# First-layer energies from rounded high and low parts on two row halves of the array, with a ring of 23 places

**Trace summary.** The page is one execution under the profiler, slowest core; times in us unless marked ns, Lnnn a source line. Parts: engine busy times, 40 slices in busy tenths (PEclk is TensorE's granted clock), DMA queues, the critical chain, the costliest instruction groups (busy, mean ns, idle before and its releaser), DMA issues.

```text
span 576.7 us, 8794 instructions; the slowest of 8 cores (573.1 to 576.7 us)
## 1 busy us (share of the span) xinstructions
PE 551.7 (96%) x3562; PEld 335.7 (58%) x3562; DVE 398.7 (69%) x538; ACT 379.4 (66%) x551; POOL 156.2 (27%) x87
## 2 busy tenths in 40 slices
PE   4999999999999999999899899999999899989996
PEld 2564333333333333333589777777888688868885
DVE  3577876777777777752887698966666877864334
ACT  3654937575757575778775455457888778874652
POOL 0763000101010101011585158664666300000000
PEclk9999999999999999999999999999999999998999
DMA  8300000000000000000000000000100011102000
GB/s 228 123 1 2 1 1 1 1 2 2 1 2 1 2 1 1 1 4 1 2 0 1 1 1 0 0 1 1 20 0 1 0 38 37 38 0 56 0 1 36
DMA packets 4346, 8.80 MB, mean 15 GB/s; under 512 B 1234, under 2 KB 1490, under 8 KB 4306
## 3 DMA queue, kind: packets, MB, share of 16 engines
q1 hardware_dynamic: 4306, 8.24, 5.2%
HBM read 6.10 MB, written 2.11 MB: 14 GB/s over the span
## 4 chain that ended last, share of the span: by engine, by line
PE 89%; DVE 7%; issue 1%; DMA 1%; ACT 1%; SPq 0%; DVEq 0%
PE ps L770 30%; PE ps L578 19%; PE ps L558 19%; PE ps L756 5%; PE ps L505 4%; PE ps L669 4%; PE ps L721 3%; DMA xs<-x_in 1%; PE ps L703 1%; PE ps L678 1%; DVE first_neg L1283 1%; PE ps L608 1%; DVE plo L1374 1%; DVE ring_halves L1173 1%; DVE xs L1277 1%
## 5 line engine op out<-in xcount | busy, mean ns | idle before, releaser
L558 PE MATMUL ps<-k0s,q0s 64*64 64x512 f32 x1024 | 132.5, 594 | 1.6 <-DVE ring_halves L1173 1.1
L1374 DVE TENSOR_TENSOR plo<-prob,phi 128x1024 fp32r<-128x1024 f32 x64 | 90.0, 1406 | 34.0 <-ACT prob L1031 34.0
L1022 ACT ACTIVATE phi<-ps 128x1024 fp32r<-128x1024 f32 x64 | 65.7, 1027 | 63.6 <-PE ps L756 63.3
L1135 POOL TENSOR_TENSOR att<-att,prob 128x1024 f32<-128x1024 f32 x30 | 74.0, 2468 | 39.7 <-DVE plo L1374 39.4
L1289 DVE TENSOR_REDUCE unit_neg<-ps 128x1 f32<-128x1024 f32 x48 | 58.7, 1224 | 37.6 <-PE ps L669 37.2
L558 PEld LDWEIGHTS ps<-k0s,q0s 64*64 64x64 f32 x1024 | 37.6, 133 | 71.6 <-issue 62.2
L770 PE MATMUL ps<-phi,v_low 128*128 128x512 f32 x256 | 70.6, 402 | 4.1 <-DVE att L1436 1.9
L770 PE MATMUL ps<-phi,v_high 128*128 128x512 f32 x256 | 69.7, 396 | 0.0
L1031 ACT ACTIVATE prob<-ps 128x1024 f32<-128x1024 f32 x64 | 65.3, 1020 | 0.0
L1173 DVE TENSOR_SCALAR_CACHE_REDUCE ring_values<-ps 128x1024 f32<-128x1024 f32 x40 | 49.0, 1224 | 21.9 <-PE ps L558 21.6
L770 PEld LDWEIGHTS ps<-phi,v_low 128*128 128x128 f32 x256 | 48.6, 191 | 16.6 <-ACT phi L1022 4.8
(11 more groups left out here) (143 smaller groups left out, 829.2 us busy)
## 6 DMA issues: line engine op xcount, KB each, us to landing
xs<-x_in SPq DMA_DIRECT2D x8, 512.0 KB, 10.4
y_out<-xs SPq DMA_DIRECT2D x8, 256.0 KB, 2.8
att<-z_dram SPq DMA_DIRECT2D x4, 256.0 KB, 4.5
att<-w_parts SPq DMA_DIRECT2D x1, 384.0 KB, 12.3
att<-w_parts SPq DMA_DIRECT2D x1, 256.0 KB, 5.0
wo0s<-w_o SPq DMA_DIRECT2D x1, 128.0 KB, 11.9
ident<-identity SPq DMA_DIRECT2D x1, 64.0 KB, 7.8
z_dram<-rzg SPq DMA_DIRECT2D x4, 2.0 KB, 3.7
```

Of the source, the lines that this page charges most:

```text
L558: last = mm(dst[h:h + D0, j, :], q0[half, t * P + h:t * P + h + D0], k0[half, cols(n)], start=True, stop=True)
L1022: nc.scalar.activation(phi[:, u % SLOTS, :].rearrange("p (k n) -> p k n", k=2), banks, ACT.Exp).then_inc(s1_hi, 1)
L1135: nc.gpsimd.tensor_tensor(zacc(n), zacc(n), prob[:, u % SLOTS, :], ALU.add).then_inc(s1_sum, 1)
L1374: nc.vector.tensor_tensor(plo[:, u % SLOTS, :], prob[:, u % SLOTS, :], phi[:, u % SLOTS, :].bitcast(F32), ALU.subtract).then_inc(s1_lo, 1)
```

**Timings so far.**

| | us |
|---|---|
| median of 3 runs | 578.3 (578.22 to 578.72) |
| profiled execution | 578.47, span of its slowest core 576.7 |
| TensorE busy | 551.7 (96% of the span) |
| VectorE busy | 398.7 (69%) |
| ScalarE busy | 379.4 (66%) |
| GpSimd busy | 156.2 (27%) |

**Reference program.**

```python
# x: (4, 256, 64, 64) float32; one image is 256 channels x 4096 positions
def layer0(x):                       # 64 query, key and value channels
    q, k, v = Wq x + bq, Wk x + bk, Wv x + bv            # each 64 x 4096
    energy = einsum('bcn,bcm->bnm', q, k)                # 4096 x 4096
    att = softmax(energy.reshape(b, hw * hw))            # ONE softmax over the whole matrix
    out = einsum('bcm,bmn->bcn', v, att)
    return gamma * (Wo out + bo) + x
def layer1(x):                       # 32 query and key channels, 256 value channels
    energy = einsum('bdi,bdj->bij', q, k)
    attention = softmax(energy, axis=-1)                 # by rows
    return gamma * einsum('bcj,bij->bci', v, attention) + x
y = layer1(layer0(x))
```

**Modification.** Queries and keys are kept as a rounded high part and a rounded low part (`q0_hi`, `q0_lo`, `ks`, `k0_lo`). ScalarE writes the high parts, VectorE the low parts. The keys' parts are written on partitions 0 to 63 and copied to 64 to 127 by DMA, one copy for each part and chunk, issued after the input loads. A block's energies are three float32r products (high by high, high by low, low by high) for each of its two query tiles: tile 0 on array rows 0 to 63, tile 1 on rows 64 to 127, each 128 columns wide and into its own bank. The low keys take the memory of four ring places: the ring has 23 places and the lead is 20 blocks. Three output projections stand two blocks later.

```diff
--- before.py
+++ after.py
@@ -50,11 +50,11 @@
 
 
 IN_VALUES, IN_LOW, IN_HALF, IN_PROB, IN_WEIGHTS = range(5)
-VALUES_PLACES = 8
+VALUES_PLACES = 4
 LOW_PLACES = 6
 HALVES_PLACES = 2 * XBUF
 PLACES = ([(IN_VALUES, s) for s in range(VALUES_PLACES)] + [(IN_LOW, s) for s in range(LOW_PLACES)]
-          + [(IN_HALF, s) for s in range(6)] + [(IN_PROB, s) for s in range(SLOTS)]
+          + [(IN_HALF, s) for s in (1, 2, 3, 0, 4, 5)] + [(IN_PROB, s) for s in range(SLOTS)]
           + [(IN_HALF, s) for s in range(6, HALVES_PLACES)] + [(IN_WEIGHTS, 0)])
 RING = len(PLACES)
 E_AHEAD = RING - 3
@@ -76,7 +76,7 @@
 SHARES_AT = BLOCKS - 12
 TURN_MAX_BEHIND = 2
 FOLD_AT = 2 * P
-WO_AT = {BLOCKS - 21: 3, BLOCKS - 19: 4, BLOCKS - 15: 5, BLOCKS - 10: 6, BLOCKS - 8: 0, BLOCKS - 6: 1, BLOCKS - 1: 2}
+WO_AT = {BLOCKS - 19: 3, BLOCKS - 17: 4, BLOCKS - 13: 5, BLOCKS - 10: 6, BLOCKS - 8: 0, BLOCKS - 6: 1, BLOCKS - 1: 2}
 SUM_AT_BLOCK = BLOCKS - 3
 WO_ORDER = list(WO_AT.values()) + [NC - 1]
 WO_BANK = {3: 4, 4: 6, 5: 4, 6: 6, 0: 0, 1: 4, 2: 6, NC - 1: 2}
@@ -200,11 +200,8 @@
 
         xs = sb("xs", [P, NC, CT, BANK], F32)
 
-        with nc.sbuf_tensor("q0s", [P, N], F32) as q0:
-            pass
         qs = sb("qs", [P, N], F32R)
-        with nc.sbuf_tensor("k0s", [P, N], F32) as k0:
-            pass
+        q0_hi, q0_lo = qs[:, 0:N // 2], qs[:, N // 2:N]
         ks = sb("ks", [P, N], F32R)
         prob = sb("prob", [P, SLOTS, WIDE], F32)
 
@@ -283,9 +280,10 @@
         v0 = v0s[:, 0:NT * D0].rearrange("p (t m) -> p t m", t=NT)
         ring_low = v0s[:, NT * D0:2 * N].rearrange("p (s n) -> p s n", s=LOW_PLACES)
 
-        with nc.sbuf_tensor("ring_values", [P, VALUES_PLACES, WIDE], F32) as ring_values:
+        with nc.sbuf_tensor("ring_values", [P, 2 * VALUES_PLACES, WIDE], F32) as ring_values:
             pass
         v_high = sb("v_high", [P, NT * C], F32R)
+        k0_lo = v_high[:, 0:N]
         v1_halves = [v[:, :].rearrange("p (t h c) -> p t h c", t=NT // 2, h=2) for v in (v_low, v_high)]
 
         def v1(t, count=1):
@@ -302,7 +300,7 @@
 
             kind, index = PLACES[i % RING]
             if kind == IN_VALUES:
-                return ring_values[:, index, :]
+                return ring_values[:, VALUES_PLACES + index, :]
             if kind == IN_LOW:
                 return ring_low[:, index, :]
             if kind == IN_HALF:
@@ -340,6 +338,8 @@
         p0_qk = sem("p0_qk")
         p0_q = sem("p0_q")
         p0_k = sem("p0_k")
+        p0_khi = sem("p0_khi")
+        k_doubled = [sem(f"k_doubled{n}") for n in range(NC)]
         p0_v = sem("p0_v")
         p0_vhi = sem("p0_vhi")
         p0_vlo = sem("p0_vlo")
@@ -430,6 +430,10 @@
                 return x1_pool, X1_ON_POOL.index(n) + 1
             return x1_dve, X1_ON_DVE.index(n) + 1
 
+        def queries(a, j, n):
+
+            return a[j * D0:(j + 1) * D0, 2 * n * P:2 * (n + 1) * P].rearrange("p (u m) -> p u m", m=P)
+
         def cols(n):
             return slice(n * BANK, (n + 1) * BANK)
 
@@ -456,6 +460,13 @@
             sp.dma_start(w1raw, weights[:, W0:W0 + W1]).then_inc(w1_loaded, 16)
             sp.dma_start(wo0s[:], wo0).then_inc(wo_loaded, 16)
 
+            for n in range(NC):
+
+                sp.wait_ge(p0_khi, n + 1)
+                sp.dma_start(ks[D0:P, cols(n)].bitcast(F32), ks[0:D0, cols(n)].bitcast(F32)).then_inc(k_doubled[n], 16)
+                sp.wait_ge(p0_k, n + 1)
+                sp.dma_start(k0_lo[D0:P, cols(n)].bitcast(F32), k0_lo[0:D0, cols(n)].bitcast(F32)).then_inc(k_doubled[n], 16)
+
 
             sp.wait_ge(consts_set, 1)
             sp.wait_ge(s0_energy, BLOCKS)
@@ -545,18 +556,19 @@
                 n, u = divmod(i, U0)
                 if i < U0 and i % 2 == 0:
 
-                    pe.wait_ge(p0_q, i // 2 + 1)
                     pe.wait_ge(p0_k, i // 2 + 1)
+                if u == 0:
+
+                    pe.wait_ge(k_doubled[n], 32)
                 if i >= EBUF:
 
                     pe.wait_ge(s0_evac, max(i - EBUF + 1, U0 if i >= U0 else 0))
                 dst = energy_banks(i)
-                for j in range(2):
-                    t = 2 * u + j
-                    half = slice(j * D0, (j + 1) * D0)
-                    for h in range(0, P, D0):
-                        last = mm(dst[h:h + D0, j, :], q0[half, t * P + h:t * P + h + D0], k0[half, cols(n)],
-                                  start=True, stop=True)
+                for q_part, k_part in ((q0_hi, ks), (q0_hi, k0_lo), (q0_lo, ks)):
+                    for j in range(2):
+                        half = slice(j * D0, (j + 1) * D0)
+                        last = mm(dst[:, j, :], q_part[half, u * P:(u + 1) * P], k_part[half, cols(n)],
+                                  start=k_part is ks and q_part is q0_hi, stop=q_part is q0_lo)
                 last.then_inc(s0_energy, 1)
 
             def turn_max(n):
@@ -888,10 +900,11 @@
 
                     act.wait_ge(p0_qk, n + 1)
                     for j in range(2):
-                        last = nc.scalar.activation(tiles_of(q0[j * D0:(j + 1) * D0, cols(n)], j),
-                                                    tiles_of(ps[0:D0, qk_bank(n), :], j), ACT.Identity,
-                                                    bias=pc[0:D0, BQK0:BQK0 + 1])
+                        last = nc.scalar.activation(queries(q0_hi, j, n), tiles_of(ps[0:D0, qk_bank(n), :], j),
+                                                    ACT.Identity, bias=pc[0:D0, BQK0:BQK0 + 1])
                     last.then_inc(p0_q, 1)
+                    nc.scalar.activation(ks[0:D0, cols(n)], ps[D0:P, qk_bank(n), :], ACT.Identity,
+                                         bias=pc[D0:P, BQK0:BQK0 + 1]).then_inc(p0_khi, 1)
                     if n == 0:
                         act.wait_ge(ident_loaded, 16)
                         nc.scalar.copy(ident_r[:], ident[:]).then_inc(ident_rounded, 1)
@@ -1151,11 +1164,13 @@
 
             def keys0(n):
 
-                dve.wait_ge(p0_qk, n + 1)
-                for half in (0, D0):
-                    last = nc.vector.tensor_scalar(k0[half:half + D0, cols(n)], ps[D0:P, qk_bank(n), :],
-                                                   pc[D0:P, BQK0:BQK0 + 1], None, ALU.add)
-                last.then_inc(p0_k, 1)
+                dve.wait_ge(p0_q, n + 1)
+                for j in range(2):
+                    low(queries(q0_lo, j, n), tiles_of(ps[0:D0, qk_bank(n), :], j), pc[0:D0, BQK0:BQK0 + 1],
+                        queries(q0_hi, j, n))
+                dve.wait_ge(p0_khi, n + 1)
+                low(k0_lo[0:D0, cols(n)], ps[D0:P, qk_bank(n), :], pc[D0:P, BQK0:BQK0 + 1],
+                    ks[0:D0, cols(n)]).then_inc(p0_k, 1)
 
             def evacuate0(i):
```

**Effect.** New time over old: 1.046, so slower.

The changed kernel takes 605.1 us (median of 9 executions) against 578.4 us before: a ratio of 1.046, 95% interval 1.0448 to 1.0470. That is 26.7 us slower; 557 us, in a range of 548 to 568, was forecast.

What follows compares the result with a forecast made beforehand. The prediction took TensorE to bound the first layer's attention. Gains of 21 us (main pairs), 3 us (between projections) and 2.5 us (lead), less 5 us at the start, made 21 to 22 us less: 557 us, range 548 to 568.

Steps and rivals of the forecast that it cites:

- TensorE sets the time there.: First layer's attention: only TensorE is waited for; VectorE's 1.22 us and ScalarE's 1.14 us stay below 1.72 us.
- The row halves run side by side, 0.64 to 0.71 us for a block's energies.: A block's energies: products on the two row halves overlap as quadrants do, taking say 0.66 us against 0.86.
- A pair of energies and value products takes 1.52 us, a gain of 0.20 us in 104 blocks.: First layer's attention: one block's energies plus value products fall from 1.72 to 1.52 us, 21 us over 104 pairs.
- The energies between the projections gain 3 us.: Energies between the projections, also bounded by TensorE: 14 x 0.20 = 3 us less.
- The first key copy waits behind the input loads, 5 us lost.: Start: block 0, before at 16.75 us, waits for the keys' DMA copy, arriving near 21.5 us: 5 us lost.
- VectorE's and ScalarE's added pieces stay under TensorE's time in the projections.: Projections: the work added to VectorE and ScalarE takes less than TensorE's time there; no size given.
- The shorter lead gives 2.5 us.: Four fewer lead blocks, four more pairs, four fewer products after the last energies: 5.2 - 6.1 + 3.4 = 2.5 us less.
- the loss in the tail: Shorter tail: little lost, as sixteen exponentials (18 us) run beside about 25 us of TensorE work.
- Slower only if the row halves don't overlap, about 630 us.: Rival, energies: six products in line take 1.28 us, 0.42 more for some 120 blocks; chance of slower 0.12.

**Why the prediction was wrong.**

**The main cause.** The change was 26.7 us slower because TensorE passes between two tile forms twice in each block of the first layer. The energies went to tiles of 64 rows by 128 columns, and the value products stayed on tiles of 64 by 64. A round trip costs 0.36 us, more than the energies save: three pairs of rounded products take 3 x 0.23 = 0.69 us where the float32 quadrants took 0.86, a gain of 0.17. The net is 0.19 us a block, 108 x 0.19 = 21 us. Two runs show it. With energies and value products in turns of two blocks, which halves the passages, the changed kernel took 586.9 us in place of 605.1. The kernel before with only its float32 energies moved to 64x128 tiles, without rounding or copies, took 615.3 us in place of 578, with 2.08 us a block in place of 1.72. The rest of the loss is the start: TensorE waits for the first copy of the keys and then runs at a lower clock, 9.9 us together.

**"TensorE sets the time there."** Right. Before and after, the chain of waits in the main loop, where energies and value products alternate, holds nothing but TensorE.

**"The row halves run side by side, 0.64 to 0.71 us for a block's energies."** Right inside the form: 0.23 us from one pair's start to the next, 0.69 us for three.

**"A pair of energies and value products takes 1.52 us, a gain of 0.20 us in 104 blocks."** This is the step that failed, and it turned the sign. It added a duration for the energies, worked out from full-array products, to one for the value products, read while their neighbours were quadrants too, and put nothing between them. The pair took 1.91 us. The missing term shows on the side that nobody changed: the value products went from 0.86 to 1.02 us. While both kinds lay on quadrants, the next kind's weights were loaded 0.43 us ahead, under the running products (at 101.76 us for products at 102.19 us, in the kernel before with only a shorter ring); in the changed kernel the first weights after a passage are recorded with their product (both at 151.63 us, both at 152.52 us). The Trainium skill, TensorEngine Tiling (Array Packing), Key Properties, says that changing the tiling mode, not just the tile, drains TensorE. By that rule each block pays at both passages, and this case's trace agrees, with 0.36 us for the two. No run separates the part of draining from that of the late weights.

**"The energies between the projections gain 3 us."** Nearly right. They already stood between products of another form (128x128), so they had passages before as well. A chunk's two blocks of energies there went from 1.88 to 1.59 us, 0.29 us in about 7 chunks, 2 us. Moving them to 64x128 tiles while they stayed float32 changed little there (1.92 us), where it cost 0.36 us a block in the main loop.

**"The first key copy waits behind the input loads, 5 us lost."** The mechanism was right, the size too small by half. The copy took 9.83 us, to 25.0 us, where 21.5 was forecast from the last load's landing before; in the kernel after, that load took 15.3 us to land in place of 11.9. TensorE idled 8.2 us. Why that load took longer is not shown. What was not thought of is the clock: it fell to 0.50, and the energies and projections right behind took 2.93 and 4.26 us in place of 1.59 and 2.83 later on, 2.8 us more. On this core the late start (25.15 in place of 16.75 us) and the clock make 11.2 us. With the first keys written on both halves by the engines, the kernel took 595.2 us, 9.9 us less.

**"VectorE's and ScalarE's added pieces stay under TensorE's time in the projections."** Right where the forecast needed it: from the first energies at 25.15 us to 58 us the chain holds only TensorE.

**"The shorter lead gives 2.5 us."** Too much. With ring, lead and moved projections alone the kernel took 577.7 us, 0.9992 of before (0.9980 to 1.0003), so 0.7 us by the medians and no gain that is clear of the noise. The loop began 5.3 us earlier and the tail had four fewer products (3.4 us), but the four more blocks in the loop cost 1.72 us each, and the tail grew by 1.1 us, 0.8 of them a wait for GpSimd's work on the output, which follows the last exponentials. The forecast had put the loss in the tail at next to nothing.

**"Slower only if the row halves don't overlap, about 630 us."** The rival named the wrong mechanism. They overlap; the loss was between the products.

The sum as measured: 21 us for the passages net of the cheaper energies, 9.9 for the start, less 2 between the projections and 0.7 for the ring, is 28 us. In the two profiles the first layer ends 28.4 us later; the second layer was 1.6 us shorter, as the kernel before ran it in part at a lower clock (0.68 from 288 to 292 us on its slowest core), and 26.7 us were measured.

With the passages halved and the first copy gone, the kernel took 578.5 us, 1.0013 of before (0.9992 to 1.0035). So even then the rounded energies bring nothing in the kernel's time, as a round trip for two blocks (0.36 us) uses up what two blocks save (2 x 0.17). Cores whose mean clock was 1.000 were a little faster than before (571.7 against 573.2 us), but the slowest of the eight, which sets the time, often wasn't one of them: from 56 to 64 us, behind the projections, two cores of the profiled execution were granted 0.50. Rounded energies on 64x64 quadrants, which would keep one tile form in the main loop, were not tried.

**What to carry to other kernels.**

Before a stream of matmuls is moved to another tile form, look at what stands next to it in TensorE's order. If the neighbours keep the old form, put a passage on each side into the sum, or batch the work so that each passage serves several blocks. A duration read inside a run of one form says nothing of the passage, and the first sign of one is that unchanged neighbours get longer. A small copy issued right behind the input loads lands when they do (here at 25.0 us, the last load near 24.6 us), and an idle TensorE pays for it a second time in clock.

**What the runs showed of the hardware.**

- A round trip between 64x64 and 64x128 tiles cost 0.36 us in the changed kernel (1.91 - 0.69 - 0.86), in the kernel before with float32 energies on 64x128 tiles (2.08 - 1.72), and in the changed kernel in turns of two blocks (3.46 - 1.38 - 1.72). It did not depend on whether the 64x128 products were float32 or rounded.
- Two rounded products of 512 columns on the two row halves took 0.23 us together at a granted clock of 1.00.
- After 8.2 us without work TensorE's granted clock was 0.50 from 24 to 28 us and 0.64 from 28 to 32 us, with TensorE busy again from 25.15 us.
- The clock also fell after a stretch in which TensorE was only in part idle, and not on every core: in the changed kernel TensorE was busy for 1.66, 1.68 and 0.86 us of the three windows of 2 us from 60 to 66 us, and the slowest core was granted 0.50 from 66 to 68 us. Five cores with waits in the same place kept 1.00.
- A copy of 128 KB between partitions landed in 2.2 us (median of eight) and, behind the input loads, in 9.83 us on the slowest core.
